# Attention in a transformer layer: normalising by the softmax denominators once per sequence instead of once per query window

**Profile.** How to read it: one execution, slowest core, us unless ns; L and a number is a source line. 1 busy time by engine, 2 the same in 40 slices (tenths; PEclk the granted TensorE clock), 3 DMA queues, 4 the chain that set the end, 5 groups by cost and what they waited for, 6 DMA issues and landing times.

```text
span 5932.3 us, 50650 instructions; the slowest of 8 cores (5900.0 to 5932.3 us)
## 1 busy us (share of the span) xinstructions
PE 3627.4 (61%) x15622; PEld 1365.9 (23%) x15622; DVE 2084.8 (35%) x3439; ACT 1969.3 (33%) x2456; POOL 248.1 (4%) x325
## 2 busy tenths in 40 slices
PE   1112575666666466868674575666666648678686
PEld 0111221111111123333232221111111113333342
DVE  5665212233333244343342212233223334343432
ACT  1222322455555213131222322455554502222311
POOL 0001000000000000000000000000000010000000
PEclk9999975777777787979787775777777778788797
DMA  7774210000000232424223210000000043224251
GB/s 222 256 275 135 43 18 4 2 3 3 3 3 3 33 105 72 149 71 138 89 96 96 43 18 4 2 3 2 3 3 3 2 100 96 93 92 133 74 161 63
DMA packets 219316, 402.12 MB, mean 68 GB/s; under 512 B 73840, under 2 KB 139568, under 8 KB 217008
## 3 DMA queue, kind: packets, MB, share of 16 engines
q1 hardware_dynamic: 108832, 220.36, 11.6%
q0 software_dynamic: 110224, 178.54, 11.5%
HBM read 369.77 MB, written 41.94 MB: 69 GB/s over the span
## 4 chain that ended last, share of the span: by engine, by line
PE 48%; DVE 19%; DMA 13%; ACT 11%; issue 8%; DVEq 1%; ACTq 0%; POOLq 0%; SPq 0%
PE ps_all L904 8%; PE ps_all L897 8%; DVE o_tmp L698 7%; PE ps_all L738 7%; ACT exps L762 6%; PE ps_all L585 6%; PE ps_all L994 5%; PE ps_all L702 4%; PE ps_all L750 4%; DMA dstream<-s_dT 3%; PE ps_all L968 3%; DMA x<-x 2%; DVE hq L959 2%; DVE o_tmp L694 2%; DMA wp_st<-w_gate 1%
## 5 line engine op out<-in xcount | busy, mean ns | idle before, releaser
L762 ACT ACTIVATE exps<-ps_all 128x1024 bf16<-128x1024 f32 x1024 | 1010.8, 1039 | 904.3 <-PE ps_all L756 501.7
L904 PE MATMUL ps_all<-tstream,xi_fm 128*128 128x512 bf16 x2048 | 786.5, 384 | 55.8 <-DMA tstream<-s_uT 55.8
L897 PE MATMUL ps_all<-tstream,xi_fm 128*128 128x512 bf16 x2048 | 787.9, 385 | 0.0
L738 PE MATMUL ps_all<-exps,v_tm 128*65 128x512 bf16 x2048 | 710.3, 430 | 95.9 <-ACT exps L762 93.5
L702 PE MATMUL ps_all<-o_tmp,ones_f 1*64 1x512 f32 x256 | 236.3, 1022 | 573.3 <-DVE o_tmp L698 573.3
L994 PE MATMUL ps_all<-dstream,hi_fm 128*128 128x512 bf16 x2048 | 469.1, 390 | 34.3 <-DMA dstream<-s_dT 26.3
L694 DVE COPY o_tmp<-ps_all 65x512 f32<-65x512 f32 x128 | 87.9, 687 | 1049.6 <-PE ps_all L738 1043.0
L698 DVE RECIPROCAL o_tmp<-o_tmp 1x512 f32<-1x512 f32 x128 | 428.1, 3344 | 14.0 <-DVE o_tmp L694 0.9
L756 PE MATMUL ps_all<-q_fm,k_fm 64*128 64x512 bf16 x1024 | 432.8, 433 | 0.0
L750 PE MATMUL ps_all<-q_fm,k_fm 64*128 64x512 bf16 x1024 | 432.2, 433 | 0.0
L914 ACT ACTIVATE silu_t<-ps_all,colb 128x512 f32<-128x512 f32 x256 | 176.0, 687 | 677.0 <-PE ps_all L897 673.8
(11 more groups left out here) (104 smaller groups left out, 3174.0 us busy)
## 6 DMA issues: line engine op xcount, KB each, us to landing
tstream<-s_gT SPq DMA_DIRECT2D x64, 1024.0 KB, 5.8
tstream<-s_uT POOLq DMA_DIRECT2D x64, 1024.0 KB, 8.4
wp_st<-w_gate SPq DMA_DIRECT2D x8, 4096.0 KB, 16.8
wp_st<-w_up SPq DMA_DIRECT2D x8, 4096.0 KB, 16.6
wp_st<-w_down SPq DMA_DIRECT2D x8, 4096.0 KB, 15.2
dstream<-s_dT SPq DMA_DIRECT2D x40, 768.0 KB, 4.6
dstream<-s_dT POOLq DMA_DIRECT2D x40, 768.0 KB, 5.2
xstage<-x SPq DMA_DIRECT2D x32, 512.0 KB, 3.7
```

Source lines behind the costliest of these rows:

```text
L738: (lambda l_, r_, po_, st_, sp_: lambda e: e.matmul(PS[0:65, po_, 0:QWS], l_, r_, start=st_, stop=sp_))(v_tm[:, kt, h, 0:65], exps[:, kt % ...
L762: (lambda d_, s_: lambda e: e.activation(d_, s_, AF.Exp, scale=ASCALE))(exps[:, kt % 3, :, :], PS[:, pa:pa + 2, 0:QWS]),
L897: (lambda l_, r_, k_, st_, sp_: lambda e: e.matmul(PS[:, k_, 0:FWS], l_, r_, start=st_, stop=sp_))(xi_fm[:, cc, k * 128:(k + 1) * 128], ts ...
L904: (lambda l_, r_, k_, st_, sp_: lambda e: e.matmul(PS[:, 4 + k_, 0:FWS], l_, r_, start=st_, stop=sp_))(xi_fm[:, cc, k * 128:(k + 1) * 128] ...
```

**Old kernel.**

- time, median of 2 runs: 6005.08 us (5997.43 to 6012.74)
- profiled execution, its own time: 5933.95 us
- its span on the slowest core: 5932.3 us (all cores 5900.0 to 5932.3)
- PE busy: 3627.4 us, 61%
- DVE busy: 2084.8 us, 35%
- ACT busy: 1969.3 us, 33%
- chain that ended last, by engine: PE 48%, DVE 19%, DMA 13%, ACT 11%, issue 8%
- granted TensorE clock, all cores: 0.801 to 0.802

**Reference program.**

```python
def attn(x):                                  # LoRA terms on q and v, scale 2.0
    q, k, v = split_heads(x @ w_qkv + b_qkv)
    q = q + (q @ a_q) @ b_q * LORA_SCALE
    v = v + (v @ a_v) @ b_v * LORA_SCALE
    attn = softmax(q @ k.T * ATTN_SCALE, axis=-1)
    return merge_heads(attn @ v) @ w_proj + b_proj

x = x + attn(layernorm(x))
x = x + bitlinear(silu(bitlinear(h, w_gate)) * bitlinear(h, w_up), w_down)   # h = layernorm(x)
```

**Patch.** The reciprocal, the spreading matmul and the multiply leave the pass. A pass now copies the 64 rows of each head from PSUM without normalising them, straight into `o_fm` (or the staging tile), and copies its row of denominators to `o_tmp`, from where a transfer puts it on one of 32 partitions of `den_all`. Behind the last pass of a sequence there is one reciprocal of all denominators. For each (j, qw) a 32 x 128 selection matrix, a new input, then spreads the right two rows over 128 partitions, and `o_fm` is multiplied in place. Apart from that, the lists of dependencies that let the second sequence overlap the end of the first are taken out everywhere, and a fence (every engine waits for all earlier work and transfers) stands in their place ahead of the second sequence.

```diff
     for s in range(BL):
+        if s > 0:
+            p.fence()
         for ti in range(KT):
...
-                  writes=[bxs] + xdeps)
+                  writes=[bxs])
...
-        def make_norm(j, qw, ob, bcb):
+        def make_evac(j, qw, ob):
             def _emit():
                 for hh, po in ((0, ob), (1, ob + 1)):
-                    p.op("vector",
-                         (lambda po_: lambda e: e.tensor_copy(
-                             o_tmp[0:65, 0:QWS], PS[0:65, po_, 0:QWS]))(po),
-                         reads=[pbuf(po), B("otmp")],
-                         writes=[B("otmp")] + (x2tiles(*rng_of(o_tmp)) if s > 0 else []))
-                    p.op("vector", lambda e: e.reciprocal(
-                        o_tmp[64:65, 0:QWS], o_tmp[64:65, 0:QWS]),
-                        reads=[B("otmp")], writes=[B("otmp")])
-                    p.op("tensor",
-                         (lambda b_: lambda e: e.matmul(
-                             PS[0:64, b_, 0:QWS], ones_f[64:65, 0:64],
-                             o_tmp[64:65, 0:QWS], start=True, stop=True))(po),
-                         reads=[B("ones"), B("otmp")], writes=[pbuf(po)])
...
                     p.op("vector",
-                         (lambda d_, b_: lambda e: e.tensor_mul(
-                             d_, o_tmp[0:64, 0:QWS], PS[0:64, b_, 0:QWS]))(dst, po),
...
+                         (lambda d_, po_: lambda e: e.tensor_copy(
+                             d_, PS[0:64, po_, 0:QWS]))(dst, po),
+                         reads=[pbuf(po)], writes=[bd])
+                    p.op("vector",
+                         (lambda po_: lambda e: e.tensor_copy(
+                             o_tmp[64:65, 0:QWS], PS[64:65, po_, 0:QWS]))(po),
+                         reads=[pbuf(po), B("otmp")], writes=[B("otmp")])
+                    pp = 4 * j + 2 * hh + qw // 2
+                    col = (qw % 2) * QWS
+                    p.dma("sync",
+                          (lambda p_, c_: lambda e: e.dma_start(
+                              out=den_all[p_:p_ + 1, c_:c_ + QWS],
+                              in_=o_tmp[64:65, 0:QWS]))(pp, col),
+                          reads=[B("otmp")], writes=[B("den")])
...
+            if j == min(3, CC - 1):
+                p.dma("sync",
+                      lambda e: e.dma_start(out=bcsel_sb[0:32, :], in_=BCSEL),
+                      writes=[B("bcsel")] +
+                      [B("k", jj) for jj in range(min(4, CC))])
         flush_norm()
+        p.op("vector", lambda e: e.reciprocal(den_all[0:32, :], den_all[0:32, :]),
+             reads=[B("den")], writes=[B("den")])
+        for j in range(CC):
+            for qw in range(NQW):
+                w = j * NQW + qw
+                bk = w % 8
+                col = (qw % 2) * QWS
+                p.op("tensor",
+                     (lambda w_, c_, bk_: lambda e: e.matmul(
+                         PS[:, bk_, 0:QWS],
+                         bcsel_sb[0:32, w_ * 128:(w_ + 1) * 128],
+                         den_all[0:32, c_:c_ + QWS],
+                         start=True, stop=True))(w, col, bk),
+                     reads=[B("bcsel"), B("den")], writes=[pbuf(bk)])
+                p.op("vector",
+                     (lambda j_, q_, bk_: lambda e: e.tensor_mul(
+                         o_fm[:, j_, q_ * QWS:(q_ + 1) * QWS],
+                         o_fm[:, j_, q_ * QWS:(q_ + 1) * QWS],
+                         PS[:, bk_, 0:QWS]))(j, qw, bk),
+                     reads=[pbuf(bk), B("ofm", j)], writes=[B("ofm", j)])
         p.fence()
```

More of the change, by code:

```diff
@@ L209, in build_program @@
     NQW = N // QWS
+    NW = CC * NQW
+    assert NQW <= 4 and CC <= 8
     FCH = 3 * C // 128
@@ L234, in build_program @@
     EYE = nc.dram_tensor("eye", [128, 128], F32, kind="ExternalInput").ap()
+    BCSEL = nc.dram_tensor("bcsel", [32, NW * 128], F32, kind="ExternalInput").ap()
     Y = nc.dram_tensor("y", [BL * N, C], F32, kind="ExternalOutput").ap()
@@ L297, in pbuf @@
         return B("psum", i)
[L299 to L324, removed]
     p.dma("sync", lambda e: e.dma_start(out=cst[:, 0:128], in_=EYE), writes=[B("cst")])
@@ L464, in build_program @@
     assert 2 * CC * C <= 2 * CC * N
+    DCOLS = max(1, NQW // 2) * QWS
+    if 4 * DCOLS <= 2 * N:
+        den_all = sb.at("den_all", [128, DCOLS], F32, v_ch.manual_sbuf_range[0])
+    else:
+        den_all = sb.alloc("den_all", [128, DCOLS], F32)
+    assert 4 * NW * 128 <= 2 * CC * N
+    bcsel_sb = sb.at("bcsel_sb", [32, NW * 128], F32, k_fm.manual_sbuf_range[0])
     attn_words = sb.cur
@@ L481, in build_program, with layernorm @@
     sb.release()
-    def layernorm(src_ap, src_buf, scratch, dbl, scratch_buf=None, extra_writes=()):
+    def layernorm(src_ap, src_buf, scratch, dbl, scratch_buf=None):
         ssq = colb[:, 0:1]
@@ L500, in layernorm @@
                 src_ap[:, ci * 512:ci * 512 + cw], part),
-                reads=[src_buf, bc, bsq], writes=[bsq, bc] + list(extra_writes))
+                reads=[src_buf, bc, bsq], writes=[bsq, bc])
         if ncq == 2:
@@ L529, in layernorm, with transpose_tile_to @@
         return rstd, nmr, brs
-    def transpose_tile_to(src_ap, src_buf, nblk, dst_fn, dst_buf, pi0=6,
-                          extra_writes=()):
+    def transpose_tile_to(src_ap, src_buf, nblk, dst_fn, dst_buf, pi0=6):
         for g0 in range(0, nblk, 4):
@@ L547, in transpose_tile_to @@
                          dst_fn(blk), PB[pi][:, gi * 128:(gi + 1) * 128]),
-                     reads=[pbuf(pi)], writes=[dst_buf] + list(extra_writes))
+                     reads=[pbuf(pi)], writes=[dst_buf])
     for s in range(BL):
+        if s > 0:
+            p.fence()
         for ti in range(KT):
@@ L554, in build_program @@
             r0 = s * N + ti * 128
-            xdeps = x2tiles(*rng_of(xstage)) if (s > 0 and ti % 2 == 0) else []
             p.dma("sync",
@@ L558, in build_program @@
                       out=d_, in_=X[a_:a_ + 128, :]))(xs, r0),
-                  writes=[bxs] + xdeps)
-            rstd, nmr, brs = layernorm(xs, bxs, sqs, ti % 2,
-                                       extra_writes=(x2tiles(*rng_of(sqs))
-                                                     if s > 0 else []))
+                  writes=[bxs])
+            rstd, nmr, brs = layernorm(xs, bxs, sqs, ti % 2)
             p.op("scalar", (lambda s_, r_, n_: lambda e: e.activation(
                 xn1t[:], s_, AF.Identity, bias=n_, scale=r_))(xs, rstd, nmr),
-                reads=[bxs, brs, B("xn1t")],
-                writes=[B("xn1t")] + (x2tiles(*rng_of(xn1t)) if s > 0 else []))
+                reads=[bxs, brs, B("xn1t")], writes=[B("xn1t")])
             transpose_tile_to(
@@ L569, in build_program @@
                 (lambda t_: lambda cc: xn1_fm[:, cc, t_ * 128:(t_ + 1) * 128])(ti),
-                B("xn1"),
-                extra_writes=(x2tiles(*rng_of(xn1_fm)) if s > 0 else []))
+                B("xn1"))
         for fc in range(FCH):
@@ L579, in build_program @@
                       [:, :, f_ * 128:(f_ + 1) * 128]))(wb, fc),
-                  writes=[bwb] + (x2tiles(*rng_of(wst_b)) if s > 0 else []))
+                  writes=[bwb])
             fcp = 4 * (fc % 2)
@@ L604, in build_program @@
                          dst, PS[:, fcp + tw % 4, 0:QWS], bqkv_sb[:, fc:fc + 1]),
-                     reads=[pbuf(fcp + tw % 4), B("bqkv")],
-                     writes=[bd] + (qk_region_deps() if s > 0 else []))
+                     reads=[pbuf(fcp + tw % 4), B("bqkv")], writes=[bd])
             if fc >= 2 * CC:
@@ L654, in build_program @@
                                      "p (a b) -> p a b", a=kn)),
-                             reads=[pbuf(pi)],
-                             writes=[B("vtm", h)] + (vtm_region_deps() if s > 0 else []))
+                             reads=[pbuf(pi)], writes=[B("vtm", h)])
         p.op("vector", lambda e: e.memset(v_tm[:, :, :, 64:65], 1.0),
-             writes=[B("vtm_ones")] + (vtm_region_deps() if s > 0 else []))
+             writes=[B("vtm_ones")])
         for j in range(CC):
@@ L712, in _emit @@
                     p.op("vector",
-                         (lambda d_, b_: lambda e: e.tensor_mul(
-                             d_, o_tmp[0:64, 0:QWS], PS[0:64, b_, 0:QWS]))(dst, po),
-                         reads=[B("otmp"), pbuf(po)],
-                         writes=[bd] + (ofm_region_deps() if s > 0 else []) +
-                         (x2tiles(*rng_of(stag_b)) if (s > 0 and hh == 1) else []))
+                         (lambda d_, po_: lambda e: e.tensor_copy(
[12 more added lines that the diff above has]
+                          reads=[B("otmp")], writes=[B("den")])
                     if hh == 1:
@@ L723, in _emit @@
                                   stag_b[0:64, 0, :]),
-                              reads=[B("stag")],
-                              writes=[B("ofm", j)] + (ofm_region_deps() if s > 0 else []))
-            return _emit
```

(27 more changed lines are left out.)

**Effect.** Run time went down by 9.1%.

| | before | after |
|---|---|---|
| time, median of all runs | 5963.8 us (5925.65 to 6053.79, 10 runs) | 5416.74 us (5364.88 to 5515.12, 11 runs) |
| profiled execution, span on the slowest core | 5932.3 us | 5363.0 us |
| granted TensorE clock, all cores | 0.801 to 0.802 | 0.821 to 0.825 |

The ratio is 0.9094, with a 95% interval from 0.9048 to 0.9140: the change makes the kernel 9.1% faster, about 540 us. In some executions of either kernel the cores of one half of the chip, or of both, get a lower granted clock and take longer; every ratio here leaves the clearly slowed ones out, the medians of times do not. With more runs the kernel before also came out 41 us lower than the median of 2 that the forecast started from.

A forecast was written before the change was run, and what follows sets the result against it. The prediction took each attention pass to be held up by a hand-over that stops TensorE. Saving 576 us, less 100 for the sequence ends and 12 for the fence, gave 464 us saved: 5545 us, between 5455 and 5690.

The forecast's parts named there:

- The hand-over falls from 12.9 to about 4.8 us: Attention pass, PSUM banks 6 and 7: copies 1.5, transfer about 2.5, copy 0.7 us; saves 8.1 us per pass.
- About 1 us more per pass, because the clock falls less: Attention pass behind the hand-over: TensorE's clock falls less, saving about 1 us more per pass.
- 9 us x 64 = 576 us: Attention loop: saving of 9 us per pass, taken over 64 passes, 576 us in all.
- The fence costs 12 us: Ahead of the second sequence: its first loads wait for the last stores, about 12 us, an estimate.
- 100 us for the end of both sequences: End of each sequence: last transfer, 1024-column reciprocal (6.7 us for both sequences), 32 fp32 matmuls (31 to 62 us); about 50 us each.
- TensorE keeps the half clock through each pass, 6117 us: Attention passes: 16 steps take 24.5 us, 29.3 with hand-over; nothing saved, additions remain, about 6117 us; slower given 0.02.

**Why the prediction was right in direction and wrong in size.**

The kernel became 9.1% faster, 5963.8 to 5416.7 us, because a pass of attention (one window of 512 queries for one pair of heads) no longer holds two PSUM banks while it normalises. The hand-over, from the first copy out of these banks to the next matmul that had to wait for it, fell from 12.9 us to 4.1 us, 64 times on a core. With the two reciprocals of a pass put back behind the release of the banks the kernel lost nothing (ratio to before 0.9056); with them ahead of the release the passes grew from 19.8 to 25.2 us and the attention stages by 349 us. A second cause, worth 73 us in the kernel before, was false order in the second sequence, which went out with the lists of dependencies.

Point by point:

- "The hand-over falls from 12.9 to about 4.8 us": right in kind, and 0.7 us too long, it took 4.12 us. The transfer that the second copy waits for held it up for 1.2 us and not for the 2.5 us assumed: it lands 1.6 us after its issue, and part of that passes under the copy of the second head's rows.
- "About 1 us more per pass, because the clock falls less": wrong as to the mechanism. Behind the hand-over TensorE still ran at half clock in every pass, for 4.6 to 4.9 us on average before (first and second sequence) and 5.0 to 5.1 us after. The Trainium skill, "TensorE: Matmul & The Clock Gate", section "HAM oscillation — how this bites in real kernels", tells of a kernel in which waits for data lower the clock again and again, so that every burst starts slow. The traces agree with that picture for hand-overs of about 4.1 us (the clock was low behind all 62 that were measured), and for a third of those of 2.98 us (21 of 62, with a row of its own for the second head's denominators). The hand-over itself gave 8.8 us for the 8.1 forecast; the remaining 0.6 us of the 9.38 us per pass fit a third exponential that runs inside the hand-over (2.86 us of ScalarE's work in it, 1.94 us before), which no run isolates. That 9.38 us came out beside the 9 forecast is luck: two misses nearly cancelled.
- "9 us x 64 = 576 us": the step that failed. It took a pass of the first sequence for all 64, and so gave the removal of the lists of dependencies no term. In the second sequence a pass took 31.43 us and not 29.13, and the changed kernel needs 19.8 us in both, so the passes gave 32 x 9.38 + 32 x 11.57 = 670 us, 94 us more than forecast. With the x2 names taken off the exponentials alone, the second sequence's passes fell from 31.43 to 29.14 us and the kernel before became 1.4% faster (0.9858).
- "The fence costs 12 us": about right, 13.0 us between the last updates of x2 and the second sequence's first scores. But the same edit removed the lists. Fence and empty lists together, with the normalisation left in the passes, gave a ratio of 0.9907, a gain where the forecast has a loss.
- "100 us for the end of both sequences": mis-sized. The attention stages less 32 passes each were 6.2 and 5.8 us before and 67.3 and 66.2 us after, 121 us in all. The reciprocal was right (6.54 us for 6.7), but the 32 spreading matmuls took 54.7 us in each sequence. The forecast had 31 to 62 us and took the middle; the granted clock was 0.50 throughout, the lower level.
- "TensorE keeps the half clock through each pass, 6117 us", the way to a slower kernel: it did not happen. In the 62 measured passes the half clock lasted 3.2 to 6.6 us behind the hand-over, then it was back at 1.00.

The sum of what was measured is 670 - 121 - 13 = 536 us, against 464 us forecast. The time lies 128 us below the forecast of 5545 us. Of that, 72 us are the sum, the 94 us of the passes less what the ends and the fence cost beyond their terms. Another 41 us are the start: the kernel before has a median of 5963.8 us over 10 runs, and the forecast subtracted from the 6005.1 us of 2 runs. The rest is rounding (6005 - 464 is 5541) and code outside the change. With the miss of the sum alone the time would have been 5458 us and with that of the start alone about 5490 us, both inside the range of 5455 to 5690 us.

**What the false order is.**

The kernel keeps one name for each tile of `x2`, and everything that lies in its space writes these names in the second sequence. That protects x2 from being overwritten, but it also orders the overlapping buffers among themselves: in the kernel before, 31 exponentials of the second sequence waited 357.9 us in total for the multiply into `stag_b`, and none in the first. Nearly all of that wait was hidden, since the scores that they also needed were just as late: over some 31 passes each, ScalarE's waits add up to 434.9 us in the second sequence and to 431.2 us in the first, where 427.2 us are put down to the scores. What was not hidden is that an exponential waited for the one before it, 1.10 us a step against 0.93 us. The Trainium skill, "Perfetto Trace Analysis", section "DVE / Act Engine Instruction (TENSOR_ADD, Activation, etc)", says that on ScalarE and VectorE the next instruction can begin to fetch once its predecessor has finished executing, while the signal to a waiting instruction goes out only when the write has been acknowledged. The 0.17 us a step fit that. In these traces the durations show it too: 487 exponentials of the second sequence took 1024 to 1025 ns each and did not overlap (498.4 us busy in all), while 494 of the first took up to 1142 ns each and did (469.3 us busy in all).

**What to carry to other kernels.**

Count what stands between the last matmul into a bank and the next one into the same bank. Copy raw values out and normalise later: the same reciprocals were free behind the release of the bank and cost 349 us ahead of it, and the last 1.1 us of the wait was worth 2.7 us a pass, since the clock then stayed up in two of three passes. Compare equal stages of one trace with each other before you multiply one pass by their number: the second sequence was 8% slower per pass, and its list of waits named the reason. An ordering list meant to protect one buffer also orders everything that shares its name, the engine's own instructions included.

**What the runs showed of the hardware that was not expected.**

- 64 fp32 matmul instructions (32 x 128 weights, 512 columns), back to back, ran 54.7 us at a granted clock of 0.50, though TensorE was busy for 54.68 us of it. The bf16 matmuls of the output projection that follow ran at 0.96. Being busy was not enough to raise the clock; whether it is the data type or the small number of rows wasn't tried.
- Idle stretches of about 0.9 us and then 1.7 to 2.1 us (3.7 us in three cases), with one matmul between them, were followed by half clock in all 62 measured passes of the changed kernel; with about 0.9 us twice that was so in 21 of 62. 3.4 us at half clock made a pass 1.36 us longer (17.96 us against 16.60).
- A reciprocal of 32 x 1024 took 6.54 us and one of 1 x 512 3.34 us: twice the columns took twice the time, so the 31 further partitions added nothing that can be seen. That is why collecting the denominators in 32 rows pays: 2 reciprocals of 6.54 us in place of 128 of 3.34 us.
